# Where the feed-forward's first x and two weight chunks are prepared at the end of a cross-attention, and the scores of the next group cut around a tile

### What does this kernel compute?

```python
def block(x, context, ...):                      # layers L0 and L3
    h = layernorm(x, g1, b1)
    x = attention(h, h, Wq1, Wk1, Wv1, Wo1, bo1) + x       # 16 heads of 64
    h = layernorm(x, g2, b2)
    x = attention(h, context, Wq2, Wk2, Wv2, Wo2, bo2) + x
    h = layernorm(x, g3, b3)
    u, gate = jnp.split(h @ Wp + bp, 2, axis=-1)           # hidden width 1024
    return u * gelu(gate) @ W2 + b2 + x

def cross_l1(x, ctx, mask, Wq, Wk, Wv, Wo, gamma, beta):   # layer L1, 8 heads of 256
    score = einsum("bhqd,bhkd->bhqk", x @ Wq, ctx @ Wk) / 16, masked
    return layernorm(softmax(score) @ (ctx @ Wv) @ Wo + x, gamma, beta)

def cross_l2(x, ctx, ...):                       # layer L2: layernorm(x), cross-attention, + x
```

### What was edited?

`normed` takes over what `prepared` answered for the normalisation, so that the feed-forward's first x is still normalised in the group with `left == 1`. Its turning (TensorE transposes, ScalarE high part, VectorE low part) and weight chunks 2 and 3 move to the group with `left == 0`. In the group with `left == 1` the tail now holds only the two merges, with the last exponentials of the next group ahead of them. In L1 the scores of the next group are issued in two halves, one on each side of `T5`.

```diff
     if attends(ph):
         after = later(ph, g, left, 2)
-        return after if attends(after[0]) or left == 1 else None
+        if attends(after[0]):
+            return after
+        return (ph + 1, 0) if left == 0 else None
...
+def normed(ph, g, left):
+
+    return (ph + 1, 0) if left == 1 and attends(ph) and not attends(ph + 1) else \
+        None if left == 0 and attends(ph) and not attends(ph + 1) else prepared(ph, g, left)
...
 # ScalarE, attention
                 if not proj:
+                    turn_x(nxt[0], 0, (ub, 0))
+                    round_chunk(ph + 1, 2)
+                    round_chunk(ph + 1, 3)
                     exps(ph, g, 4, psS[0])
...
-                if left == 1:
+                if left == 1 and attends(ph + 1):
                     round_chunk(ph + 1, 2)
                 round_o(ph, g, 3)
-                if left == 1:
+                if left == 1 and attends(ph + 1):
                     round_chunk(ph + 1, 3)
                 if proj:
                     exps(*proj, 0, psS[0])
                     exps(*proj, 1, psS[1])
                     drain_v(proj[0], 1, ub + 11)
+                    if not nxt:
+                        exps(*proj, 2, psS[2])
+                        exps(*proj, 3, psS[3])
...
 # VectorE, attention (norms now go by ahead = normed(ph, g, left))
                 drain_turned(ph, g, 3)
+                if not proj:
+                    turn_x(*nxt, (ub, 0))
...
                     reciprocals(ph, g, 6)
+                    dve.wait_ge(wa_split, wa_due(ph + 1, 2))
+                    low_chunk(ph + 1, 2)
                     reciprocals(ph, g, 7)
+                    low_chunk(ph + 1, 3)
                     drain_turned(ph, g, 6)
                     drain_turned(ph, g, 7)
...
+                    if not nxt:
+                        for i in range(3):
+                            reciprocals(*proj, i)
...
                     if use[0] == "M":
                         residual(ph, g, b, psO if proj else psG)
+                        if proj and not nxt and b == 0:
+                            reciprocals(*proj, 3)
...
-                    if use == "M0" and left == 1:
+                    if use == "M0" and left == 1 and attends(ph + 1):
                         dve.wait_ge(wa_split, wa_due(ph + 1, 2))
                         low_chunk(ph + 1, 2)
-                    if use == "M1" and left == 1:
+                    if use == "M1" and left == 1 and attends(ph + 1):
                         low_chunk(ph + 1, 3)
...
 # TensorE, attention, last group
                     for i in range(4):
                         turn_probabilities(ph, g, i)
+                    turn_x(*nxt, 0, free)
                     pe.wait_ge(pt_ready, qb + 4)
                     scores(ph, g, 1)
...
 # TensorE, L1
                 if left:
-                    context_scores(g + 1, 0)
+                    context_scores(g + 1, 0, [0])
                 next_tiles(5)
+                if left:
+                    context_scores(g + 1, 0, [1])
                 if left >= 2:
                     turn_x(*nxt, at("X0"), free)
```

More of the change, by code:

```diff
@@ L717, in attention @@
                     drain_v(proj[0], 1, ub + 11)
+                    if not nxt:
+                        exps(*proj, 2, psS[2])
+                        exps(*proj, 3, psS[3])
                 order = tail_order(nxt)
-                for use, k in zip(order, ring_places(order)):
+                for use, k in zip(order if proj else [], ring_places(order)):
                     if use[0] in "XC":
@@ L722, in attention @@
                         turn(nxt[0], int(use[1]), ub + p0 + k, k % 2)
-                    if use in ("X0", "X1") and proj:
+                    if proj and use in ("X0", "X1"):
                         exps(*proj, 2 + int(use[1]), psS[2 + int(use[1])])
@@ L1070, in attention @@
                 own_writes(ph, g)
+                ahead = normed(ph, g, left)
                 def norms(start, end):
-                    if nxt:
+                    if ahead:
                         for n in range(start, end):
-                            norm_part(*nxt, n)
+                            norm_part(*ahead, n)
                 drain_turned(ph, g, 0)
@@ L1132, in attention @@
                     score_maxima(*proj, 3)
-                order = tail_order(nxt)
+                    if not nxt:
+                        for i in range(3):
+                            reciprocals(*proj, i)
+                order = tail_order(nxt if proj else None)
                 for use, k in zip(order, ring_places(order)):
@@ L1514, in merge_quarter @@
                     for b in range(2):
+                        if o == 0:
+                            pe.wait_ge(g_drained[b], hb + 1)
                         merge_part(psG, b, 2 * o)
@@ L1606, in mlp, with context_scores @@
                     ins.then_inc(m_full, 1)
-            def context_scores(g, i):
+            def context_scores(g, i, halves=range(2)):
                 b, j = i // 2, i % 2
@@ L1616, in context_scores @@
                     pe.wait_ge(exp_done, quads_before(L1PH, g) + 1)
[L1617 to L1620, removed]
+                if 0 in halves:
+                    pe.matmul(ps[:, :].rearrange("p (h n) -> p h n", h=4), ones_top[:, :],
+                              mask_tile[:, tok].unsqueeze(1).to_broadcast([P, 4, P]),
+                              start=True, stop=False, skip_group_check=True)
+                for p in halves:
                     pe.matmul(ps[:, p * GT:(p + 1) * GT], TT[:, H1 + 2 * j + p, tok],
@@ L1626, in context_scores @@
                                         start=False, stop=True, skip_group_check=True)
-                ins.then_inc(s_full, 1)
+                if 1 in halves:
+                    ins.then_inc(s_full, 1)
             def reassociated(ph, g, left):
```

### Where does the old version spend its time?

How to read it: one execution, slowest core, us unless ns; L and a number is a source line. 1 busy time by engine, 2 the same in 40 slices (tenths; PEclk the granted TensorE clock), 3 DMA queues, 4 the chain that set the end, 5 groups by cost and what they waited for, 6 DMA issues and landing times.

```text
span 2038.4 us, 49273 instructions
## 1 busy us (share of the span) xinstructions
PE 1991.1 (98%) x17632; PEld 1838.8 (90%) x17632; DVE 1361.1 (67%) x3705; ACT 1116.9 (55%) x4058; POOL 563.5 (28%) x552
## 2 busy tenths in 40 slices
PE   6999999999999999999989999999999999999999
PEld 6999999999899977888878999999999999998999
DVE  6766677777767533444468777776666777777665
ACT  4555566565654434544546565655555666565443
POOL 1222242222433300111102222422222322224333
PEclk9999999999999999999999999999999999999999
DMA  4300002000040020000002000003000020000000
GB/s 148 89 0 0 0 7 74 7 10 5 1 150 0 1 83 6 11 5 10 6 11 94 6 10 5 1 2 89 0 0 0 7 74 6 10 5 2 12 15 16
DMA packets 37108, 49.94 MB, mean 24 GB/s; under 512 B 10369, under 2 KB 31873, under 8 KB 35713
## 3 DMA queue, kind: packets, MB, share of 16 engines
q1 hardware_dynamic: 36562, 47.20, 7.5%
q10 hardware_dynamic: 432, 1.21, 0.2%
HBM read 46.31 MB, written 2.10 MB: 24 GB/s over the span
## 4 chain that ended last, share of the span: by engine, by line
PE 91%; DVE 4%; ACT 4%; issue 1%; POOL 0%; DMA 0%; DVEq 0%; SPq 0%
PE psG L1359 12%; PE psG L1361 11%; PE psG L1360 11%; PE psS L1454 7%; PE psS L1405 7%; PE psO L1489 7%; PE psO L1359 5%; PE psO L1361 5%; PE psO L1360 5%; PE psS L1361 3%; PE psS L1360 3%; PE psS L1359 3%; ACT Pr L605 1%; PE psO L1645 1%; PE psS L1625 1%; PE psS L1621 1%
## 5 line engine op out<-in xcount | busy, mean ns | idle before, releaser
L516 POOL TENSOR_TENSOR Pr<-Pr,rsum 128x512 f32<-128x512 f32 x352 | 374.6, 1078 | 1272.2 <-DVE rsum L981 1269.8
L605 ACT ACTIVATE Pr<-psS,negmax 128x128 f32<-128x128 f32 x1408 | 498.1, 396 | 124.4 <-DVE negmax L972 124.3
L1359 PE MATMUL psG<-hTh,WAh 128*128 128x256 f32 x1088 | 325.2, 299 | 8.9 <-DVE hTl L940 7.0
L605 ACT ACTIVATION_READ_ACCUMULATOR Pr<-psS,negmax 128x1 f32 x1408 | 331.0, 235 | 0.0
L1361 PE MATMUL psG<-hTh,WAl 128*128 128x256 f32 x1088 | 309.3, 284 | 0.0
L1360 PE MATMUL psG<-hTl,WAh 128*128 128x256 f32 x1088 | 309.0, 284 | 0.0
L972 DVE TENSOR_REDUCE negmax<-psS 128x4 f32<-128x512 f32 x352 | 223.8, 683 | 106.5 <-PE psS L1454 90.5
L1359 PE MATMUL psO<-WBh,Oh 128*128 128x256 f32 x864 | 251.8, 291 | 0.0
L986 DVE COPY big<-psS 128x512 f32<-128x512 f32 x320 | 215.4, 685 | 46.9 <-PE psS L1405 44.5
L1361 PE MATMUL psO<-WBh,Ol 128*128 128x256 f32 x864 | 244.3, 283 | 0.0
L1360 PE MATMUL psO<-WBl,Oh 128*128 128x256 f32 x864 | 244.2, 283 | 0.0
(11 more groups left out here) (183 smaller groups left out, 4474.0 us busy)
## 6 DMA issues: line engine op xcount, KB each, us to landing
cRaw<-in_ctx SPq DMA_DIRECT2D x32, 192.0 KB, 2.4
raw<-in_L_xattn_Wq SPq DMA_DIRECT2D x3, 1024.0 KB, 5.0
raw<-in_L_xattn_Wo SPq DMA_DIRECT2D x3, 1024.0 KB, 13.3
raw<-in_L_xattn_a_Wq SPq DMA_DIRECT2D x2, 1024.0 KB, 6.1
raw<-in_L_xattn_a_Wo SPq DMA_DIRECT2D x2, 1024.0 KB, 14.5
cRaw<-in_ctx SPq DMA_DIRECT2D x32, 64.0 KB, 2.2
raw<-in_L_xattn_ff_Wp SPq DMA_DIRECT2D x1, 2048.0 KB, 7.7
raw<-in_L_xattn_Wq SPq DMA_DIRECT2D x1, 2048.0 KB, 7.5
```

Source lines behind the costliest of these rows:

```text
L516: pool.tensor_tensor(p4, p4, rsum[:, i % 4, :].unsqueeze(2).to_broadcast([P, 4, P]), ALU.mult).then_inc(p_ready, 1)
L605: ins = act.activation(Pr[:, i % 4, h * P:(h + 1) * P], scores[:, h * P:(h + 1) * P], ACT.Exp, bias=negmax[:, i % 4, h:h + 1], accum_out=e ...
L1359: pe.matmul(ps, lh, rh, start=start, stop=False)
```

### How fast was the old version?

| | us |
| --- | --- |
| median of 3 runs | 2039.15 |
| lowest to highest | 2038.08 to 2040.82 |
| the profiled execution | 2040.23 |
| its span in the trace | 2038.4 |
| TensorE matmul busy in it | 1991.1 (98%) |
| VectorE busy | 1361.1 (67%) |
| ScalarE busy | 1116.9 (55%) |
| GpSimd busy | 563.5 (28%) |

### What was expected?

TensorE was taken to bound the kernel, unevenly where the change acts. Two transitions at 4.7 us (9.4) plus 2.7 us in L1 gave 12 us, less one for reappearing waits: 2028 us, range 2023.5 to 2034.

### Did it help?

New time over old: 0.9962, so close to no change.

| | before | after |
| --- | --- | --- |
| median of 6 runs each, us | 2038.62 | 2031.08 |
| lowest to highest | 2035.91 to 2041.37 | 2028.38 to 2032.66 |
| the profiled execution's span | 2038.4 | 2030.9 |
| TensorE matmul busy in it | 1991.1 | 1986.3 |

The ratio is 0.9962, with a 95% interval of 0.9951 to 0.9973: some 7.5 us faster. The profiled execution of the changed kernel took 2032.66 us, the slowest of its six.

The account below looks back on a forecast made before the run.

Parts of the forecast that it names:

- The preparation moved into the last group of the cross-attention: Both transitions from cross-attention to feed-forward: moving x and weight work later saves net 4.7 us each, 9.4 us in all.
- TensorE idles and then runs at 1.2 GHz at the old place: Cross-attention's end: removing TensorE's waits saves about 2.6 us idle and, if the clock holds, 2.5 to 3 us slow matmuls.
- The wait for the copies: After the four transposes in the last cross group: TensorE waits only about 0.9 us for the copies to SBUF.
- Two low parts stand between the reciprocals and copies of quads 6 and 7, perhaps 0.7 us: Last cross group, on VectorE: the moved low parts give back perhaps 0.7 us of each transition's saving.
- the prediction's net of 4.7 each: Each cross-attention to feed-forward transition: idle time and slow matmuls saved, less 0.7 us given back, leave 4.7 us.
- The way to the other side that was named: Last quads: moved work delays maxima and reciprocals, half clock covers merges, 5 us lost per transition: 2046 us; slower given 0.04.
- Six waits in L1 at 0.45 us, 2.7 us: L1 groups: half the scores cover the drain the second x transpose waits for, removing six waits of about 0.45 us.

### Why the prediction held, and which of its terms were wrong

The prediction was 2028 us, in a range of 2023.5 to 2034; 2031.08 came out, 7.5 us less than before, of 11 forecast. The direction and the range were right. The shares were not: the main cause of the gain is the scores in two halves in L1, which alone, put into the kernel before, took it from 2038.74 to 2033.61 us. That is 5.1 us, where the prediction had 2.7. The preparation moved into the last group of the cross-attention, forecast as the main part with 9.4 us in the two transitions from a cross-attention to the feed-forward, brought 2.5 us by the medians and 1.65 by the traces. That the sum still fell into the range was partly luck: one term was too small by 2.4 us and the other too large by 7 or more, and they made up for each other in part.

**TensorE idles and then runs at 1.2 GHz at the old place: right.** The reciprocals that the last group's first probabilities need (quads 2 and 3; a quad is the probabilities of four heads) had stood behind the feed-forward's preparation. With that moved, TensorE's four transposes of quads 0 to 3 run without a gap from 551.55, and the 32 score products behind them run in 2.06 us where they took 3.78, at a granted clock of 1.00. The wait for the copies was forecast at 0.9 us and is 0.90. From the start of the first transition to the end of the 32 weighing products behind the scores the changed kernel took 17.34 us where the kernel before took 23.82: 6.48 us saved, a little more than the 5.1 to 5.6 forecast.

**"Two low parts stand between the reciprocals and copies of quads 6 and 7, perhaps 0.7 us": this step failed.** The rest of the first transition became 6.26 us longer, and that of the second 5.17 us. The low parts are 4.4 and 3.3 us of it: with them moved behind the copies, and nothing else, the transitions took 31.2 us each where the changed kernel's trace has 35.6 and 34.5. VectorE's low parts and GpSimd's normalisations held each other up, so two normalisations took 3.92 us instead of 2.04; the copies and the last weighing products followed late, by 2.1 us in the first transition; TensorE was busy for only 1.25 of three microseconds, and its clock went to 1.2 GHz for the next six, which held the output merges and cost the other 2.3 us. The remaining 1.9 us that each transition gave back stand in no term of the prediction. Nearly all of that is TensorE's wait of 1.84 us for GpSimd's normalisation of quad 4, which is there with the low parts inside or behind. VectorE turns the moved x (554.65 to 556.93) just ahead of the maxima that this normalisation needs, and ScalarE's two moved roundings stand ahead of its exponentials; which of the two makes the wait was not tried.

With the low parts behind the copies the transitions are 4.6 and 4.7 us shorter than the 35.9 of the kernel before, so the prediction's net of 4.7 each was there to be had, but not with this order on VectorE, and as the sum of a larger gain and a larger loss than it named.

**The way to the other side that was named happened in part.** It said that the moved x and low parts would hold up the maxima and reciprocals of the last quads, that TensorE would idle there, and that the half clock would then cover the merges. The low parts did that. The moved x stands ahead of the wait for quad 4, but the clock stayed at 1.00 behind that wait. With x moved and the two weight chunks left in the group ahead, the end of the group ran at full clock, and the time lost was at the start, a 2.4 us wait for copies behind the second low part, in a kernel of 2029.46 us.

**Six waits in L1 at 0.45 us, 2.7 us: right in mechanism, half the size.** The waits went as forecast, and the chain to the next exponentials was not held up. But the price was read off the idle time in the row, and that is not what a break cost in this dense stream. From the x transpose ahead of the wait to the first score product the trace has 1.41 us before and 0.54 after, 0.87 us for a wait shown as 0.54; six of these are 5.2 us, and 5.1 were measured.

### What carries over to other kernels?

When preparation moves out of one wait, write down what it stands ahead of in its new place, on each in-order engine: two low parts of 1.2 us each between two reciprocals cost 4.4 us in one transition, more than the 3.5 us for which TensorE idled at the place that they left. Put such work behind the last thing that TensorE waits for, where its engine is idle anyway. Price a broken stream by the distance from one instruction's start to the next, with and without the wait, and not by the idle time shown.

### What did the runs show of the hardware that was not expected?

A normalisation on GpSimd took 1.93 and 2.02 us while VectorE ran subtractions of two SBUF operands, and two took 2.04 us in all when it ran none. Of VectorE's own two subtractions the first took 1.20 us and the second, which began under a normalisation, 1.98 us, where each took 1.22 with GpSimd idle. The four together took 4.08 us (564.62 to 568.70); one after another they would take 2.04 + 2 x 1.22 = 4.48. So overlap of these two bought little.

The granted clock fell at three different places, each time behind a stretch in which TensorE had worked little: behind 1.46 busy of three microseconds in the kernel before, 1.25 in the changed one, 0.99 with x moved and the two weight chunks left in the group ahead. With the low parts behind the copies there was a stretch of 1.16 busy of three, with one wait of 1.84 us in it, and the clock did not fall there. The longest single wait ahead of the fall was 1.32 us in the kernel before. So one gap's length did not tell whether it would; what does is left open here.

Executions of one kernel differ with their mean granted clock: of the 14 of the kernel before, the fastest span was 2034.0 us at 0.997 and the slowest 2041.2 us at 0.992. That spread is nearly as large as the gain, so one execution set against another could not have shown it.
